# Token chunks of 124 instead of 106 in an audio tower: six chunks a sequence, the last one padded

## The edit

A chunk has 124 tokens (W = 496). Six chunks cover 744 tokens, so that the last chunk has two padded tokens, which are not stored; the input is padded with zeros in DRAM. There are 24 halves. With 124 + 8 rows a chunk's window of inputs no longer fits in 128 partitions, so the eight rows behind the chunk are loaded apart, for the four sequences as 32 partitions, squared and summed, spread to one column for each sequence, and added to the window sums by a second, accumulating matmul. The triangular system has eight diagonal blocks of 16 (SIDE = 128) instead of seven. The experts' phase keeps its groups of 106 under a name of its own (TE). The order of the work in every engine's slot is another.

```diff
-T = 106
-CH = L // T
+T = 124
+CH = -(-L // T)
+LAST = L - (CH - 1) * T
 XR = T + TAPS - 2
-XS = XR + 1
+OVER = TAPS - 1
+LP = CH * T + OVER
...
-SIDE = 112
+SIDE = 128
...
-GROUPS = B * CH
+TE = 106
+CHE = L // TE
+GROUPS = B * CHE
...
+    c[:, BAND_OVER:BAND_OVER + T] = (T + i % OVER < j + TAPS)[:, :T]
+    c[:, OWN_SEQ:OWN_SEQ + Q] = (i // OVER == j)[:, :Q]
...
         # SyncE
-        sp.dma_start(xin[q][:, :, :], x_t[bass.ds(ch * T, XS), ...])
+        sp.dma_start(xin[q][:, :, :], x_t[bass.ds(ch * T, T), ...])
+        sp.dma_start(xov[q][:, :], x[bass.ds(o * 2 * Q + q * Q, Q), bass.ds(ch * T + T, OVER), :])
...
-                    at(read_blocks, s - 2)
-                    at(store_x2, s - 4)
                     at(store_logits, s - 4)
...
                     at(write_system, s - 1)
+                    at(read_blocks, s - 1)
+                    at(store_x2, s - 3)
...
         # TensorE
-        nc.tensor.matmul(bank(q, 1)[0:T, 0:Q], c(BAND, XS, T), ssq[q][:, :], start=True, stop=True)
+        nc.tensor.matmul(bank(q, 1)[0:T, 0:Q], c(BAND, T, T), ssq[q][:, :], start=True, stop=False)
+        nc.tensor.matmul(bank(q, 1)[0:T, 0:Q], c(BAND_OVER, Q * OVER, T), ovsq[q][:, :], start=False, stop=True)
...
-                    at(lambda h: invert_xy(h, 5), s - 3)
-                    at(turn_x2, s - 4)
-                    at(invert_p_last, s - 3)
-                    at(route, s - 4)
-                    at(invert_y_last, s - 3)
-                    at(solve, s - 3)
-                    at(turn_v, s - 2)
-                    at(turn_norm_x, s - 1)
-                    at(read_updates, s - 3)
-                    at(project_q, s - 1)
-                    at(project_ab, s - 1)
-                    at(project_k, s - 1)
                     at(read_state_q, s - 3)
+                    at(state_gain, s - 3)
                     at(project_v, s - 1)
-                    at(state_gain, s - 3)
...
                     at(products_kq, s - 1)
+                    at(lambda h: invert_xy(h, 5), s - 2)
+                    at(turn_v, s - 1)
+                    at(invert_p_last, s - 2)
+                    at(turn_x2, s - 3)
+                    at(invert_y_last, s - 2)
+                    at(solve, s - 2)
+                    at(turn_norm_x, s)
+                    at(route, s - 3)
+                    at(project_q, s)
+                    at(project_ab, s)
+                    at(project_k, s)
+                    at(read_updates, s - 2)
...
         # VectorE, sum_squares
-        inc(nc.vector.reduce_sum(ssq[q][:, :], xsq[q][:, :, :], X), "ssq_done", q)
+        inc(nc.vector.reduce_sum(ovsum[q][:, :], xovsq[q][:, :], X), "ovsum_done", q)
+        nc.vector.reduce_sum(ssq[q][:, :], xsq[q][:, :, :], X)
+        wait("ovsum_done", h)
+        inc(nc.vector.tensor_tensor(ovsq[q][:, :], c(OWN_SEQ, Q * OVER, Q),
+                                    ovsum[q][:, :].to_broadcast([Q * OVER, Q]), ALU.mult), "ssq_done", q)
...
         # GpSimd, squares
+        nc.gpsimd.tensor_tensor(xovsq[q][:, :], xov[q][:, :], xov[q][:, :], ALU.mult)
```

More of the change, by code:

```diff
@@ L42 @@
 HW = 64
-GROUPS = B * CH
-assert CH * T == L and B * E == 128
+TE = 106
+CHE = L // TE
+GROUPS = B * CHE
+assert CHE * TE == L and Q * OVER == 32 and B * E == 128
 IDENT, TRI_LE, TRI_GT, BAND = 0, 128, 128 + T, 128 + 2 * T
-CENTRE = BAND + T
+BAND_OVER = BAND + T
+OWN_SEQ = BAND_OVER + T
+CENTRE = OWN_SEQ + Q
 MEAN, ONES, GROUP, EARLIER, PICK = CENTRE + 128, CENTRE + 256, CENTRE + 384, CENTRE + 512, CENTRE + 640
@@ L96, in constants, with tower @@
     return c
-def tower(nc, x, x_turned, consts, vecs, rows, wconv, wlin, wab, bab, wr, w1, b1, w2, b2, slots, out, x2_rows, logits, zone, ranks):
+def tower(nc, x, x_turned, consts, vecs, row_bias, wconv, wlin, wab, bab, wr, w1, b1, w2, b2, slots, out, x2_rows, logits, zone, ranks):
     f32, bf16, i32, u32 = mybir.dt.float32, mybir.dt.bfloat16, mybir.dt.int32, mybir.dt.uint32
@@ L107, in tower @@
         wr_sb = ctx.enter_context(nc.sbuf_tensor("wr_sb", [128, E], f32))
-        tokens_phase(nc, banks, cst, wr_sb, x, x_turned, consts, vecs, rows, wconv, wlin, wab, bab, wr, out, x2_rows,
+        tokens_phase(nc, banks, cst, wr_sb, x, x_turned, consts, vecs, row_bias, wconv, wlin, wab, bab, wr, out, x2_rows,
                      logits, zone, f32, i32, ACT, X)
@@ L111, in tower, with tokens_phase @@
                       f32, bf16, i32, u32, ACT, X)
-def tokens_phase(nc, banks, cst, wr_sb, x, x_turned, consts, vecs, rows, wconv, wlin, wab, bab, wr, out, x2_rows,
+def tokens_phase(nc, banks, cst, wr_sb, x, x_turned, consts, vecs, row_bias, wconv, wlin, wab, bab, wr, out, x2_rows,
                  logits, zone, f32, i32, ACT, X):
@@ L136, in tokens_phase @@
         ab_b = sb("ab_b", [128, 2])
-        xin = pair("xin", [XS, Q, CIN])
-        xsq = pair("xsq", [XS, Q, CIN])
-        ssq = pair("ssq", [XS, Q])
+        xin = pair("xin", [T, Q, CIN])
+        xsq = pair("xsq", [T, Q, CIN])
+        ssq = pair("ssq", [T, Q])
+        xov = pair("xov", [Q * OVER, CIN])
+        xovsq = pair("xovsq", [Q * OVER, CIN])
+        ovsum = pair("ovsum", [Q * OVER, 1])
+        ovsq = pair("ovsq", [Q * OVER, Q])
         xT = pair("xT", [128, Q, XR])
@@ L192, in tokens_phase @@
         S, PLACE = {}, {}
-        for names in ("xin_loaded", "xsq_done", "ssq_done", "xT_loaded", "wsum_ready conv_ready convT_ready xnT_ready",
+        for names in ("xin_loaded", "xsq_done", "ovsum_done ssq_done", "xT_loaded", "wsum_ready conv_ready convT_ready xnT_ready",
                       "wmax_done wroot_done weps_done wrec_done wcol_done",
@@ L257, in tokens_phase, with rows @@
         NW = 10
+        def rows(ch):
+            return T if ch < CH - 1 else LAST
         x_t = x.rearrange("b t c -> t b c")
@@ L309, in load @@
                     wait_prev("xsq_done", h)
-                    sp.dma_start(xin[q][:, :, :], x_t[bass.ds(ch * T, XS), bass.ds(o * 2 * Q + q * Q, Q), :])\
+                    sp.dma_start(xin[q][:, :, :], x_t[bass.ds(ch * T, T), bass.ds(o * 2 * Q + q * Q, Q), :])\
+                        .then_inc(S["xin_loaded"][q], 16)
+                    sp.dma_start(xov[q][:, :], x[bass.ds(o * 2 * Q + q * Q, Q), bass.ds(ch * T + T, OVER), :])\
                         .then_inc(S["xin_loaded"][q], 16)
@@ L322, in zero @@
                     sp.wait_ge(S["st_done"][q], 1)
-                    sp.dma_start(zone[q, :, :].rearrange("k x -> (k x)").rearrange("(p x) -> p x", p=112),
-                                 st[q][0:112, 0:128]).then_inc(S["zone_in"][q], 16)
+                    sp.dma_start(zone[q, :, :].rearrange("k x -> (k x)").rearrange("(p x) -> p x", p=128),
+                                 st[q][:, 0:128]).then_inc(S["zone_in"][q], 16)
                 def write_system(h):
@@ L366, in store_logits @@
                     wait("lg_done", h)
-                    sp.dma_start(logits[:, bass.ds(o * 2 * Q + q * Q, Q), bass.ds(ch * T, T)],
-                                 lg[q][:, :].rearrange("e (i t) -> e i t", i=Q)).then_inc(S["lg_stored"][q], 16)
+                    sp.dma_start(logits[:, bass.ds(o * 2 * Q + q * Q, Q), bass.ds(ch * T, rows(ch))],
+                                 lg[q][:, :].rearrange("e (i t) -> e i t", i=Q)[:, :, 0:rows(ch)]).then_inc(S["lg_stored"][q], 16)
                 def store_x2(h):
@@ L372, in store_x2 @@
                     wait("x2_done", h)
-                    sp.dma_start(x2_t[bass.ds(ch * T, T), bass.ds(o * 2 * Q + q * Q, Q), :], x2N[q][:, :, :])\
+                    sp.dma_start(x2_t[bass.ds(ch * T, rows(ch)), bass.ds(o * 2 * Q + q * Q, Q), :],
+                                 x2N[q][0:rows(ch), :, :])\
                         .then_inc(S["x2_stored"][q], 16)
@@ L378, in store_h2 @@
                     wait("h2_done", h)
-                    sp.dma_start(out_t[bass.ds(ch * T, T), bass.ds(o * 2 * Q + q * Q, Q), :], h2N[q][:, :, :])\
+                    sp.dma_start(out_t[bass.ds(ch * T, rows(ch)), bass.ds(o * 2 * Q + q * Q, Q), :],
+                                 h2N[q][0:rows(ch), :, :])\
                         .then_inc(S["h2_stored"][q], 16)
@@ L384, in _ @@
                 sp.dma_start(vec[:, :], vecs).then_inc(weights_loaded, 16)
-                sp.dma_start(row_b[:, :, :].rearrange("p k f -> p (k f)"), rows.partition_broadcast(128))\
+                sp.dma_start(row_b[:, :, :].rearrange("p k f -> p (k f)"), row_bias.partition_broadcast(128))\
                     .then_inc(weights_loaded, 16)
@@ L666, in _ @@
                     at(pair_decays, s - 1)
+                    at(window, s)
                     at(running_decays, s - 1)
-                    at(window, s)
                     at(convolve, s)
+                    at(turn_inverse, s - 2)
                     at(turn_k, s - 1)
-                    at(turn_inverse, s - 2)
                     at(turn_q, s - 1)
+                    at(lambda h: invert_p(h, 4), s - 2)
                     at(turn_conv, s)
```

(113 more changed lines are left out.)

24 lines of the change are left out of this document (12 added, 12 removed).

## What the kernel has to compute

```python
conv = conv1d(x, kernel)                          # valid, 9 taps: 750 -> 742
v = conv * where(wnorm < 1, 1, 1 / (wnorm + EPS)) # wnorm: norm of the 9-row window
h = relu(tanh(|v| * LAM) * v / |v| + bias)
xn = layernorm(h)
q, k, v = (silu(dwconv4(linear(xn, W), cw)) for W, cw in ...)   # q, k to unit length
# recurrence over the tokens, for each sequence
Sk = St @ k_t
St = a_t * (St - b_t * outer(Sk, k_t)) + b_t * outer(v_t, k_t)
o_t = St @ q_t
h = h + linear(rmsnorm(o) * silu(linear(xn, Wg)), Wo)
x2 = layernorm(h); probs = softmax(x2 @ Wr, axis=tokens)
for e in range(8):                                # the 1024 best tokens of expert e
    idx = top_k(probs[:, e], 1024)
    h[idx] += probs[idx, e] * (gelu(x2[idx] @ W1[e] + b1[e]) @ W2[e] + b2[e])
```

## Baseline

| | before |
|---|---|
| median of 3 runs | 1290.72 us (1288.56 to 1294.79) |
| the profiled execution, its own time | 1286.81 us |
| its span in the profile | 1285.0 us |
| TensorE busy | 984.6 us (77%) |
| VectorE busy | 846.5 us (66%) |
| ScalarE busy | 749.1 us (58%) |
| GpSimd busy | 656.7 us (51%) |
| granted TensorE clock, mean | 0.895 |

### Profiler output for the unedited kernel

One profiled execution on the slowest core, in us unless ns is written; L12 is line 12 of the kernel. 1 busy time (PEld: TensorE's weight loads), 2 busy tenths in 40 slices (PEclk: granted clock), 3 DMA queues, 4 the chain that ended last, 5 costly groups with the idle time before them and its releaser, 6 DMA issues. The chain is left out here.

```text
span 1285.0 us, 21152 instructions
## 1 busy us (share of the span) xinstructions
PE 984.6 (77%) x6542; PEld 748.3 (58%) x6542; DVE 846.5 (66%) x2822; ACT 749.1 (58%) x1983; POOL 656.7 (51%) x788
## 2 busy tenths in 40 slices
PE   2688888888888888888888888888741115878983
PEld 1366666666666666667676666667631113655652
DVE  2368888888888888888878887886427754233210
ACT  1667777777777777777777777775220002334331
POOL 1345555555555555555555555554110007688874
PEclk9789999999999999999999999997655555899887
DMA  3011111111111111111111111110011001343332
GB/s 100 12 21 28 37 32 33 31 33 32 32 32 31 32 32 32 32 33 34 33 35 34 32 32 36 33 33 22 15 44 38 0 18 46 56 77 60 61 54 23
DMA packets 117606, 46.01 MB, mean 36 GB/s; under 512 B 73064, under 2 KB 114952, under 8 KB 117496
## 3 DMA queue, kind: packets, MB, share of 16 engines
q1 hardware_dynamic: 105320, 36.09, 11.9%
q0 software_dynamic: 11264, 8.40, 4.7%
q10 hardware_dynamic: 912, 0.19, 0.1%
HBM read 26.24 MB, written 18.40 MB: 35 GB/s over the span
## 5 line engine op out<-in xcount | busy, mean ns | idle before, releaser
L999 DVE SCALAR_TENSOR_TENSOR act<-lin,vec,act 128x424 f32<-128x424 f32 x252 | 208.2, 845 | 3.0
L869 ACT ACT_TABLE_LOAD x112 | 143.7, 1283 | 2.0
L1942 POOL DMA_INDIRECT xs<-x_rows,idx x64 | 62.6, 978 | 131.9 <-DVE idx L1891 112.7
L1423 POOL TENSOR_SCALAR act<-lin,vec 128x424 f32<-128x424 f32 x84 | 64.7, 779 | 117.7 <-PE bank L419 99.8
L1952 POOL DMA_INDIRECT out<-y,idx x64 | 101.2, 1582 | 32.7 <-issue 25.6
L451 PE MATMUL bank<-xT,conv_w 128*128 128x424 f32 x280 | 114.1, 544 | 0.0
L1471 POOL TENSOR_TENSOR ue<-u,dec 106x512 f32<-106x512 f32 x28 | 32.4, 1156 | 141.1 <-DVE u L1212 141.1
L419 PE MATMUL bank<-inv,ua 106*106 106x64 f32 (+1 forms) x672 | 75.3, 257 | 19.9 <-DVE inv L1055 19.3
L685 ACT ACTIVATE act<-act 128x424 f32<-128x424 f32 x84 | 46.8, 557 | 72.0 <-DVE act L999 71.3
L419 PEld LDWEIGHTS bank<-inv,ua 106*106 106x106 f32 (+1 forms) x672 | 62.9, 160 | 32.8 <-DVE inv L1055 28.9
L1912 DVE TENSOR_TENSOR y<-bank,b2s 128x512 f32<-128x512 f32 x16 | 11.1, 692 | 105.8 <-PE bank L1704 105.8
(11 more groups left out here) (233 smaller groups left out, 2773.8 us busy)
## 6 DMA issues: line engine op xcount, KB each, us to landing
xT<-in_xt SPq DMA_DIRECT2D x56, 113.0 KB, 3.7
out<-h2N SPq DMA_DIRECT2D x28, 212.0 KB
x_rows<-x2N SPq DMA_DIRECT2D x28, 212.0 KB
xin<-in_x SPq DMA_DIRECT2D x28, 114.0 KB
ub<-zone SPq DMA_DIRECT2D x28, 112.0 KB
zone<-ua SPq DMA_DIRECT2D x168, 4.0 KB
w1s<-in_w SPq DMA_DIRECT2D x8, 256.0 KB, 2.9
w2s<-in_w SPq DMA_DIRECT2D x8, 256.0 KB, 3.4
```

The costliest lines, as they stand in the source:

```text
L869: nc.scalar.preload_act_table_set(name)
L999: inc(nc.vector.scalar_tensor_tensor(tiles(act[j][q]), lin[j][q][:, :, k:k + T], v(V_CW + DW * j + k), tiles(act[j][q]), ALU.mult, ALU.add ...
L1423: inc(nc.gpsimd.tensor_scalar(tiles(act[j][q]), lin[j][q][:, :, 0:T], v(V_CW + DW * j), v(V_CB + j), ALU.mult, ALU.add), "tap0_done", q)
L1942: nc.gpsimd.indirect_dma_start(xs[e % RING][:, g, :], None, x2_rows, bass.IndirectOffsetOnAxis(idx[:, e, g:g + 1], 0)).then_inc(gathered[e ...
```

## Timing with the edit

New time over old: 0.9447, so faster.

| | before | changed |
|---|---|---|
| median | 1289.64 us (1286.60 to 1294.79, 4 runs) | 1218.67 us (1217.74 to 1220.35, 4 runs) |
| ratio, 95% interval | 1 | 0.9447 (0.9414 to 0.9481) |
| profiled execution, its own time and span | 1286.81 and 1285.0 us | 1219.06 and 1217.2 us |
| TensorE busy, matmuls | 984.6 us, 6542 | 946.5 us, 5790 |
| VectorE, ScalarE, GpSimd busy | 846.5, 749.1, 656.7 us | 780.7, 671.7, 590.6 us |

The time fell by 71 us. The forecast was 1235 us, within 1208 to 1262.

A forecast was written before the change was run, and what follows sets the result against it. The token phase was taken as bound by the slot, a software-pipelined pass over four sequences. From 1291 us, 54 gained by fewer, wider slots, 5 given back by the drain and 7 gained by reordering made 1235 us, between 1208 and 1262.

The forecast's parts named there:

- Four slots fewer, worth 122 us: Token phase: removing four of 28 slots, each 30.6 us, was to save 122 us before the remaining slots widen.
- I take a slot to grow by about what TensorE's work grows: Token-phase slot: TensorE's added work, 2.8 us, was to lengthen each slot from 30.6 to about 33.4 us.
- The reordered queues, credited 0.3 us a slot: Work order in the slots: mostly the old cycle cut at another place, credited 0.3 us a slot, 7 us.
- The drain: After the last slot: a chain of the same wider work, expected to give back some 5 us.
- The other side: Token-phase slot: waits and hand-overs also stretch by 1.17, to 35.8 us, kernel near 1299 us; slower had chance 0.03.

## Review

### Why the prediction was right, and where its sum was off

**The outcome and its cause.** The kernel went from 1289.64 to 1218.67 us because six chunks a sequence mean 24 passes of the pipeline instead of 28, while each pass grew by far less than its tokens: from 30.57 to 32.59 us, 7% for 17%. Counted between the first and the last pass, 27 periods of 30.57 us became 23 of 32.59, which is 76 us less; the fill, the drain and the experts' phase gave back 8 us. Only products and vector operations that stream along the tokens grow with the chunk (the convolution, 4.00 to 4.60 us). Products with 128 columns, operations with the tokens on the partitions, four table loads of 1283 ns and the many small operations cost what they cost for a smaller chunk. The Trainium skill, "ScalarE: Activation LUTs", section "What ACT_TABLE_LOAD costs", gives about 1283 ns for every table set; the trace agrees.

**Four slots fewer, worth 122 us: right.** The kernel before with six chunks of 106, the last 106 tokens left out, took 1208.37 us with one stall of 39.6 us that its own filling-in caused; without the stall that is 118 to 124 us less than before, by the trace's span and by the runs' median, and its other periods were 30.7 us.

**"I take a slot to grow by about what TensorE's work grows": wrong as a rule, near in its number.** TensorE's work grew by 3.0 us a slot (2.8 were forecast), the slot by 2.0. TensorE had idle time in a slot and took up part of it. With the routing product issued twice, 1.0 us more on TensorE, the slot grew by 0.24 us only; with the pair-decay product issued twice it grew by 0.73. What fits both is a ring, a closed chain of hand-overs through three engines whose legs add up to one steady slot: 7.9 us of TensorE, 8.1 of ScalarE, and 16.6 of VectorE, in which it waits 3.2 for TensorE and GpSimd. A microsecond of TensorE counts for most of its price where it lies in the chain and for little beside it. Adding up the busiest engine's growth misses that. That VectorE and ScalarE carry the other legs was read from the timeline and not tried by a run.

**The reordered queues, credited 0.3 us a slot: the term that was mis-sized.** At 124 the new order is worth 34.01 - 32.59 = 1.42 us a slot, 31 us of the kernel (1249.25 us with the chunks of 124 in the old order). It is not a gain that adds to the chunk's: with chunks of 106 the new order made the kernel 3.4% slower (1336.00 us). The wider chunk came with two more operations on VectorE ahead of the product that sums squares over the convolution's window, and TensorE, which had stood still for 0.4 us a slot in front of that product in the kernel before, stood there for 1.6 us or more in every steady slot of the old order at 124; in 13 of 21 steady slots its clock then fell, and the convolution behind it took 6.0 to 7.5 us instead of 4.6. With only the sum of squares, the right side and the squares moved ahead in the old order, the kernel took 1213.48 us, so taking away this one pause, and the fall of the clock behind it, was worth no less than the whole new order. I had read the new order as the old cycle cut elsewhere, which is nearly so; what I did not ask was how far the two new operations would stretch the wait at the old place.

The Trainium skill, "TensorE: Matmul & The Clock Gate", section "HAM oscillation — how this bites in real kernels", describes a loop in which TensorE waits in every round, falls to half its clock and starts the next round slow. This case's traces agree in kind (1.00 before the pause, 0.58 in the 4 us behind it, 0.52 in 7 us of the run with 106), with pauses of 1.3 and 1.6 us, shorter than those of the section's case, but not in every round: with the same pause the clock held in 8 of 21 steady slots.

**The sum.** Forecast 33.4 less 0.3, or 33.1 us a slot; measured 32.59: over 23 periods 12 us, most of the 16 us by which the forecast was high. The drain gave back 2.2 us where 5 were set down. The widening and the order were both off, in opposite senses: the chunk alone in the old order cost 3.4 us a slot where 2.8 were forecast, and the order gave 1.4 where 0.3 was credited. That the sum came this near is in part luck: 0.6 us of one error stood against 1.1 us of the other. **The other side**, a slot that stretches by a factor of 1.17 to 35.8 us, did not come, not even in the old order with its pauses.

### What to carry to other kernels

When a tile of a pipelined kernel grows, count what does not grow with it, and price that by whole slots saved. Do not add up the busiest engine's extra work: find the ring of hand-overs that sets the slot, since a microsecond more on TensorE cost 0.7 to 0.8 us in its own leg here and 0.2 to 0.4 beside it. Then look for the one wait on TensorE that the new operations stretch, because a pause can cost twice, by itself and by the clock behind it; moving the producers ahead in their queues was worth as much here as reordering everything.

### What the runs showed of the hardware that was not expected

- The same pause of about 1.6 us in front of the same convolution, slot after slot, was followed by a fallen clock in 13 of 21 steady slots and not in the other eight (33.1 us a slot there). The mean of such slots is a mixture and no price of any one thing. In the changed kernel's stretch from 400 to 600 us no wait of a matmul was over 1.0 us, and the clock was 1.00.
- A product of 32 x 4 elements on VectorE took 0.92 us in the old order at 124 (in the median slot too), where, in one slot, an addition of GpSimd had begun 0.35 us before it (566.42 us, 1.27 us long) and both ended at 567.69; with the three producers moved ahead it took 0.15 us. So about 0.77 us of the 1.60 us pause lay in this meeting. The Trainium skill, "SBUF — State Buffer", section "SBUF: two separate sides", says that VectorE and GpSimd share a port pair, and that a VectorE operation with two SBUF inputs and a GpSimd instruction that reads SBUF exclude each other there, the first to start holding the pair to its end; the trace agrees with that, but no run took the meeting away by itself.
